# Attention and product-key scores on quarters of the array, a GpSimd subtraction with one wide exponential, and stages that end with one barrier less

### What is the reference?

```python
# L0 attention: quantised projections, 16 heads of 16, 64 context tokens per batch
scores = einsum('bhnd,bhld->bhnl', q, k) / sqrt(16) + mask
o = einsum('bhnl,bhld->bhnd', softmax(scores), v)

# L0 feed-forward: product keys, 4 heads, two halves of 64, 128 keys each
sim1 = einsum('bthd,hkd->bthk', q1, keys[:, :, 0, :])
sim2 = einsum('bthd,hkd->bthk', q2, keys[:, :, 1, :])
# top 8 of each, the top 8 of their 64 sums choose and weigh the experts

# L3 attention: gated, with a key mask
attn = einsum('blhd,bmhd->bhlm', q, k) * 16 ** -0.5
attn = where(memory_mask[:, None, None, :], attn, -inf)
attn = nan_to_num(softmax(attn, axis=-1), nan=0.0)
out = sigmoid(x @ wg.T) * (einsum('bhlm,bmhd->blhd', attn, v) @ wo.T)
```

### Which lines change?

In both attention stages `km` holds four masks of two heads each instead of eight of one, and each score matmul works on one half of the contraction rows and one half of the columns, 256 wide; the heads come out in another order. In the product-key stage the two key halves are multiplied separately, each on half of the contraction rows, and the block-diagonal `bdk` with its clearing is gone. In the key-masked stage GpSimd subtracts the row maxima from the whole group, VectorE no longer negates them, and ScalarE takes one exponential of 1024 columns instead of 16 of 64. The block that cleared a stage's semaphores is gone; GpSimd clears them at the start of the following stage.

```diff
@@ -62,6 +62,18 @@
         self.bank = [ctx.enter_context(nc.psum_tensor(f"bank{i}", [P, 512], FP32)) for i in range(8)]
+        self.stale = []
+    def clear_stale(self, pool):
+        for sems, ctx in self.stale:
+            for s in sems:
+                pool.sem_clear(s)
+    def release_stale(self):
+        for sems, ctx in self.stale:
+            ctx.close()
+        self.stale = []
...
@@ -81,16 +93,13 @@
     def sem(self, name):
-        s = self.ctx.enter_context(self.nc.semaphore(f"{self.name}_{name}"))
+        s = self.sem_ctx.enter_context(self.nc.semaphore(f"{self.name}_{name}"))
         self.sems.append(s)
     def close(self):
-        with self.nc.Block() as block:
-            @block.gpsimd
-            def _(pool):
-                for s in self.sems:
-                    pool.sem_clear(s)
+        self.core.stale.append((self.sems, self.sem_ctx))
         self.ctx.close()
...
@@ -1191,24 +1204,25 @@
     def scores_pe(pe, t, par, g):
-        for n in range(2):
-            u = S0 + 2 * g + n
-            pe.wait_ge(in_emptied, t * NIN + Q0 + 2)
-            in_free(pe, t, u)
-            for k in range(2):
-                h = 2 * n + k
-                i = nc.tensor.matmul(in_bank(par, u)[:, k * 256:(k + 1) * 256], qT[:, h, g * P:(g + 1) * P], bdk[:, h, :],
+        u = S0 + 2 * g
+        pe.wait_ge(in_emptied, t * NIN + u)
+        pe.sem_inc(passed, 1)
+        for h in range(NH):
+            for s in range(2):
+                half = slice(64 * s, 64 * s + 64)
+                i = nc.tensor.matmul(in_bank(par, u + s)[:, h * P:(h + 1) * P], qT[half, h, g * P:(g + 1) * P], keys[half, h, :],
                                      start=True, stop=True)
-            i.then_inc(in_filled, 1)
+                if h == NH - 1:
+                    i.then_inc(in_filled, 1)
             act.wait_ge(picked, (t - 1) * PG + g + 1)
-        for n in range(2):
-            u = S0 + 2 * g + n
-            in_wait(act, t, u)
-            nc.scalar.activation(sims[:, g, 2 * n:2 * n + 2, :].rearrange("p h k -> p (h k)"), in_bank(par, u)[:],
+        for s in range(2):
+            u = S0 + 2 * g + s
+            in_wait(act, t, S0 + 2 * g + 1)
+            nc.scalar.activation(sims[:, g, s, :, :].rearrange("p h k -> p (h k)"), in_bank(par, u)[:],
                                  ACT.Copy).then_inc(in_emptied, 1)
...
@@ -1224,16 +1238,16 @@
         for b in range(NB):
-            i = nc.scalar.activation(tab[g][h][:, b * P:(b + 1) * P], sims[:, g, h, P:2 * P], ACT.Identity,
-                                     bias=sims[:, g, h, b:b + 1])
+            i = nc.scalar.activation(tab[g][h][:, b * P:(b + 1) * P], sims[:, g, 1, h, :], ACT.Identity,
+                                     bias=sims[:, g, 0, h, b:b + 1])
         i.then_inc(sum_act, 1)
         nc.gpsimd.tensor_tensor(out=tab[g][h][:].rearrange("p (a b) -> p a b", b=P),
-                                in0=sims[:, g, h, P:2 * P].unsqueeze(1).broadcast_to([P, NB, P]),
-                                in1=sims[:, g, h, 0:NB].unsqueeze(2).broadcast_to([P, NB, P]), op=ALU.add).then_inc(sum_pool, 1)
+                                in0=sims[:, g, 1, h, :].unsqueeze(1).broadcast_to([P, NB, P]),
+                                in1=sims[:, g, 0, h, 0:NB].unsqueeze(2).broadcast_to([P, NB, P]), op=ALU.add).then_inc(sum_pool, 1)
...
@@ -2175,7 +2191,9 @@
     kT = sb("kT", [P, C, UNIT])
-    km = [sb(f"km{i}", [P, C, BU, H8, S]) for i in range(2)]
+    H4 = H8 // 2
+    hmask4, hmask4_made = sb("hmask4", [P, H4]), sem("hmask4_made")
+    km = [sb(f"km{i}", [P, C, BU, H4, S]) for i in range(2)]
     KM_ACT, KM_DVE = ((0,), (1,)) if quant else ((), (0, 1))
...
@@ -2344,10 +2367,12 @@
         act.wait_ge(emptied[KEYS % 2], t * 3 + KEYS // 2 + 1)
+        if is_int(t, 0):
+            act.wait_ge(hmask4_made, 1)
         for c in KM_ACT:
-            for h in range(half * H8 // 2, (half + 1) * H8 // 2):
+            for h in range(half * H4 // 2, (half + 1) * H4 // 2):
                 i = nc.scalar.activation(km[par][:, c, :, h, :], kT[:, c, :].rearrange("p (b k) -> p b k", k=S), ACT.Copy,
-                                         scale=hmask[:, h:h + 1])
+                                         scale=hmask4[:, h:h + 1])
             if half:
...
@@ -2357,11 +2382,11 @@
         if is_int(t, 0):
-            dve.wait_ge(weights_in, n_in)
+            dve.wait_ge(hmask4_made, 1)
         for c in chunks:
             nc.vector.tensor_tensor(out=km[par][:, c, :, :, :],
-                                    in0=kT[:, c, :].rearrange("p (b k) -> p b k", k=S).unsqueeze(2).broadcast_to([P, BU, H8, S]),
-                                    in1=hmask[:].unsqueeze(1).unsqueeze(3).broadcast_to([P, BU, H8, S]),
+                                    in0=kT[:, c, :].rearrange("p (b k) -> p b k", k=S).unsqueeze(2).broadcast_to([P, BU, H4, S]),
+                                    in1=hmask4[:].unsqueeze(1).unsqueeze(3).broadcast_to([P, BU, H4, S]),
                                     op=ALU.mult).then_inc(km_dve, 1)
...
@@ -2513,11 +2538,15 @@
             pe.wait_ge(km_dve, (t + 1) * len(KM_DVE))
+        if g == 0 or not quant:
+            pe.sem_inc(passed, 1)
         for c in range(C):
-            for b in range(2):
-                i = nc.tensor.matmul(SB[g][c][64 * b:64 * b + 64, :], qT[par][:, c, (2 * g + b) * S:(2 * g + b + 1) * S],
-                                     km[par][:, c, 2 * g + b, :, :].rearrange("p h k -> p (h k)"), start=not quant, stop=(not quant or b == 1),
-                                     skip_group_check=True)
+            for r, b in ((0, 0), (1, 1), (0, 1), (1, 0)):
+                rows = slice(64 * r, 64 * r + 64)
+                i = nc.tensor.matmul(SB[g][r][64 * b:64 * b + 64, c * H4 * S:(c + 1) * H4 * S],
+                                     qT[par][rows, c, (2 * g + b) * S:(2 * g + b + 1) * S],
+                                     km[par][rows, c, 2 * g + b, :, :].rearrange("p h k -> p (h k)"), start=not quant,
+                                     stop=(not quant or c == C - 1), skip_group_check=True)
         i.then_inc(scored, 1)
...
@@ -2535,27 +2564,37 @@
         if quant:
-            for c in range(C):
-                i = nc.vector.tensor_reduce(out=nmax[:, g, c * H8:(c + 1) * H8], in_=SB[g][c][:].rearrange("p (h k) -> p h k", k=S),
+            for r in range(2):
+                i = nc.vector.tensor_reduce(out=nmax[:, g, r * H8:(r + 1) * H8], in_=SB[g][r][:].rearrange("p (h k) -> p h k", k=S),
                                             axis=AX.X, op=ALU.max)
                 dve.wait_ge(pT_ready, n - 1)
-            for c in range(C):
-                i = nc.vector.tensor_tensor(out=pr[g][:, c * H8:(c + 1) * H8, :], in0=SB[g][c][:].rearrange("p (h k) -> p h k", k=S),
+            for r in range(2):
+                i = nc.vector.tensor_tensor(out=pr[g][:, r * H8:(r + 1) * H8, :], in0=SB[g][r][:].rearrange("p (h k) -> p h k", k=S),
                                             in1=neg[par][:, g, :].unsqueeze(1).broadcast_to([P, H8, S]), op=ALU.add)
             dve.wait_ge(s_read, n + 1)
-            nc.vector.tensor_reduce(out=nmax[:, g, :], in_=pr[g][:], axis=AX.X, op=ALU.max).then_inc(soft_chain.sem, 1)
+            nc.vector.tensor_reduce(out=nmax[:, g, :], in_=pr[g][:], axis=AX.X, op=ALU.max).then_inc(m_ready, 1)
+            return
         dve.wait_ge(soft_chain.sem, soft_chain.next())
+    def shift_pool(pool, t, g):
+        pool.wait_ge(m_ready, t * GU + g + 1)
+        nc.gpsimd.tensor_tensor(out=pr[g][:], in0=pr[g][:], in1=nmax[:, g, :].unsqueeze(2).broadcast_to([P, NH, S]),
+                                op=ALU.subtract).then_inc(below_max, 1)
     def exp_act(act, t, g):
+        if not quant:
+            act.wait_ge(below_max, t * GU + g + 1)
+            nc.scalar.activation(pr[g][:].rearrange("p h k -> p (h k)"), pr[g][:].rearrange("p h k -> p (h k)"), ACT.Exp).then_inc(e_ready, 1)
+            return
         act.wait_ge(m_ready, t * GU + g + 1)
-        for h in range(NH):
-            s_ = SB[g][h // H8][:, (h % H8) * S:(h % H8 + 1) * S] if quant else pr[g][:, h, :]
-            i = nc.scalar.activation(pr[g][:, h, :], s_, ACT.Exp, bias=nmax[:, g, h:h + 1])
+        for s in range(NH):
+            s_ = SB[g][s // H8][:, (s % H8) * S:(s % H8 + 1) * S]
+            i = nc.scalar.activation(pr[g][:, s, :], s_, ACT.Exp, bias=nmax[:, g, s:s + 1])
         i.then_inc(e_ready, 1)
...
@@ -2582,9 +2621,10 @@
         pe.wait_ge(emptied[V0 % 2], t * 3 + V0 // 2 + 1)
-        for p in range(NH // 2):
+        for s in range(NH // 2):
+            p = pair_of(s)
             for b in range(2):
-                i = nc.tensor.matmul(OB[g][64 * b:64 * b + 64, p * 2 * HV:(p + 1) * 2 * HV], pT[:, p, 64 * b:64 * b + 64],
+                i = nc.tensor.matmul(OB[g][64 * b:64 * b + 64, p * 2 * HV:(p + 1) * 2 * HV], pT[:, s, 64 * b:64 * b + 64],
```

(34 more changed lines are left out.)

### What did one profiled run look like?

One profiled execution on the slowest core, in us unless ns is written; L12 is line 12 of the kernel. 1 busy time (PEld: TensorE's weight loads), 2 busy tenths in 40 slices (PEclk: granted clock), 3 DMA queues, 4 the chain that ended last, 5 costly groups with the idle time before them and its releaser, 6 DMA issues. The chain is left out here.

```text
span 4469.0 us, 75168 instructions
## 1 busy us (share of the span) xinstructions
PE 3938.7 (88%) x25479; PEld 3286.7 (74%) x25480; DVE 2667.5 (60%) x6005; ACT 2026.6 (45%) x5275; POOL 901.0 (20%) x742
## 2 busy tenths in 40 slices
PE   6885999999999886999999999699989997887791
PEld 4554899999776774788888888588878886665771
DVE  6886998998577227555555555444443334776633
ACT  6885666666322433444434443333333334665140
POOL 1112323233100432000000000122223331000245
PEclk9997999999998996999999999899999998998695
DMA  2001000000001005111111111422232221001244
GB/s 69 15 15 45 1 1 1 0 0 1 22 21 50 1 6 177 46 41 38 40 39 35 39 39 39 111 70 69 69 99 73 75 70 36 15 12 41 92 135 130
DMA packets 149039, 209.51 MB, mean 47 GB/s; under 512 B 20593, under 2 KB 87953, under 8 KB 148369
## 3 DMA queue, kind: packets, MB, share of 16 engines
q1 hardware_dynamic: 141888, 187.14, 13.7%
q0 software_dynamic: 6864, 18.75, 1.5%
HBM read 178.18 MB, written 27.66 MB: 46 GB/s over the span
## 5 line engine op out<-in xcount | busy, mean ns | idle before, releaser
L1227 ACT ACTIVATE peer_tab<-peer_sims 128x128 f32<-128x128 f32 x1024 | 305.7, 393 | 0.0
L1234 POOL TENSOR_TENSOR peer_tab<-peer_sims 128x2048 f32<-128x2048 f32 x64 | 246.3, 3868 | 289.2 <-ACT peer_sims L1211 260.0
L1282 DVE SCALAR_TENSOR_TENSOR peer_tab<-peer_tab,peer_th 128x2048 f32<-128x2048 f32 x128 | 298.3, 2373 | 2.6 <-ACT peer_tab L1227 2.3
L1299 PE MATMUL bank<-ident,peer_tab 128*128 128x128 f32 x2048 | 247.8, 275 | 24.6 <-DVE peer_tab L1282 24.6
L1299 PEld LDWEIGHTS bank<-ident,peer_tab 128*128 128x128 f32 x2048 | 234.5, 142 | 37.9 <-DVE peer_tab L1282 25.4
L1349 PE MATMUL bank<-peer_wd,peer_hh 128*128 128x256 f32 x1024 | 242.0, 379 | 1.3 <-DVE peer_hh L1340 1.3
L1322 PE MATMUL bank<-peer_hT,peer_wg 128*128 128x256 f32 x1024 | 242.7, 380 | 0.0
L640 DVE TENSOR_TENSOR moe2a_b<-moe2a_a,moe2a_spread 128x512 f32<-128x512 f32 x104 | 78.7, 757 | 236.2 <-ACT moe2a_a L614 233.2
L1322 PEld LDWEIGHTS bank<-peer_hT,peer_wg 128*128 128x128 f32 x1024 | 195.1, 191 | 26.6
L640 DVE TENSOR_TENSOR moe2b_b<-moe2b_a,moe2b_spread 128x512 f32<-128x512 f32 x96 | 68.0, 708 | 233.3 <-ACT moe2b_a L614 232.9
L1349 PEld LDWEIGHTS bank<-peer_wd,peer_hh 128*128 128x128 f32 x1024 | 188.2, 190 | 24.2 <-DVE peer_hh L1340 1.9
(11 more groups left out here) (503 smaller groups left out, 11191.6 us busy)
## 6 DMA issues: line engine op xcount, KB each, us to landing
mha_wo<-mha_wo SPq DMA_DIRECT2D x128, 256.0 KB, 2.7
moe2b_spread<-moe_shares SPq DMA_DIRECT2D x48, 256.0 KB, 3.1
moe2a_spread<-moe_shares SPq DMA_DIRECT2D x40, 256.0 KB, 3.3
m_y_rows<-moe_y SPq DMA_DIRECT2D x79, 128.0 KB, 1.7
att_ctxT<-in_ctxT_dram SPq DMA_DIRECT2D x32, 256.0 KB, 2.7
lin_ctxT<-in_ctxT_dram SPq DMA_DIRECT2D x16, 256.0 KB, 2.7
mem_ctxT<-in_ctxT_dram SPq DMA_DIRECT2D x16, 256.0 KB, 2.8
mem_ctx<-in_ctx_dram SPq DMA_DIRECT2D x16, 256.0 KB, 3.2
```

Of the source, the lines that this page charges most:

```text
L1227: i = nc.scalar.activation(tab[g][h][:, b * P:(b + 1) * P], sims[:, g, h, P:2 * P], ACT.Identity, bias=sims[:, g, h, b:b + 1])
L1234: nc.gpsimd.tensor_tensor(out=tab[g][h][:].rearrange("p (a b) -> p a b", b=P), in0=sims[:, g, h, P:2 * P].unsqueeze(1).broadcast_to([P, NB ...
L1282: nc.vector.scalar_tensor_tensor(out=tab[g][h][:], in0=tab[g][h][:], scalar=th[:, g, h:h + 1], in1=tab[g][h][:], op0=ALU.is_ge, op1=ALU.mu ...
L1299: i = nc.tensor.matmul(TB[n % 2][:, j * P:(j + 1) * P], tab[g][h][:, blk * P:(blk + 1) * P], core.ident[:], start=(j == 0 and h == 0), sto ...
```

### How fast was the old version?

| what | us |
| --- | --- |
| median of 3 runs (lowest, highest) | 4469.21 (4468.95, 4474.68) |
| the profiled execution, its own time | 4470.75 |
| its span | 4469.0 |
| quantised attention, 112 to 335: busy TensorE, VectorE, ScalarE, GpSimd | 186.86, 185.10, 194.65, 28.22 of 223 |
| product keys, 1000 to 1150: the same | 149.67, 135.84, 95.99, 47.14 of 150 |
| key-masked attention, 3850 to 3900: the same | 44.77, 37.02, 35.25, 3.65 of 50 |
| key-masked attention, period of one unit (3887.86 to 3973.68 is four) | 21.45 |
| last operation of the quantised attention to first of product keys (366.50 to 369.49) | 2.99 |
| VectorE, `past` (L1255, 128x32), shortest and median of 32 | 0.181, 3.470 |

### Did it help?

The edit saved 1.5% of the run time.

The changed kernel takes 4401.77 us (median of 4 runs, 4398.69 to 4410.25); the kernel before took 4471.94 us in its 4 runs. The ratio is 0.9846, with a 95% interval of 0.9829 to 0.9863.

What follows compares the result with a forecast made beforehand. It took the quantised attention as busy over 80% on three engines, the product keys as held by TensorE, the key-masked attention as a VectorE-TensorE chain; 22 + 29 + 22 + 7 = 80 us less gave 4390 us, range 4340 to 4435.

Steps and rivals of the forecast that it cites:

- quarters of the array overlap: Scores of both attention stages: quarters of TensorE's array run together as halves do, so a group's scores cost about 1 us instead of 1.94.
- The quantised attention was forecast at 22 us: Quantised attention: TensorE sheds about 2 us per unit, ScalarE 1.8, VectorE 1.1; counted 1.4 us for each of 16 units.
- The key-masked attention was forecast at 29 us: Key-masked attention: half a spread (1.1 us) and about 1 us of scores leave its chain; counted 1.8 us per unit.
- a slower VectorE: Key-masked attention: VectorE may be slowed while GpSimd runs its subtraction of about 2 us, so only 1.8 us per unit is counted.
- its unlikely case: Quarters do not overlap, weight loads cost 1 us per group, VectorE stalls behind the subtraction: about 4500 us; slower 0.05.
- The exponential: Key-masked attention: exponentials of 3.92 us become one of about 1 us behind a GpSimd subtraction; path only some 1 us shorter.
- the path that ends last: Key-masked attention: the path through subtraction and exponential, some 1 us shorter, was said not to be the one ending last.
- The product keys were forecast at 22 us: Product-key stage: 16 score passes per tile, 3.8 us, would halve; 30 us over 16 tiles, 22 counted as VectorE is 90% busy.
- The joins were forecast at 7 us: Ends of the stages: one barrier less at each, 7 us in all.

### Why was the prediction right on the sum and wrong on its terms?

The forecast was 4390 us (4340 to 4435), 80 us less than before. Measured were 4401.77 us, about 70 us less, within the range. The largest cause of the gain is the scores of the quantised attention on quarters of TensorE's array. A group's scores fell from 1.94 us at full clock (3.23 where the clock was at its lower level for most of the time) to 1.09, and the stage from 363.9 to 334.8 us. With scores and spreads put back to the old form, in both attention stages, the quantised one was at 363.4 us again, and with the score matmuls alone issued twice at 356.2, where a steady unit of 256 rows took 20.38 us (20.49 before, 18.74 after the change).

- **That quarters of the array overlap** was concluded from two halves overlapping, and it was right: sixteen passes of 256 columns took 1.09 us, 68 ns each, where one on the whole array takes 236 ns.
- **The quantised attention was forecast at 22 us and gave 29.1.** The mechanism was right and the size short. The forecast sized TensorE's saving from scores at full clock, 2 us per unit; in the kernel before the granted clock was 0.59 over one group's scores of a unit, after a wait, and they took 3.23 us. On the mean a group's scores fell from 2.49 to 1.29 us, 2.4 us per unit. With ScalarE's spread of the keys done twice the stage took only 3.0 us more, hardly more than it varies by between kernels that have it alike (333.1 to 337.2 us), and with VectorE's done twice 8.9, so the order of the engines by busy time (ScalarE first) did not tell which one held it.
- **The key-masked attention was forecast at 29 us and gave 5.8: this step failed.** The shorter scores and spreads did give 23.6 us there, measured with the old softmax kept (376.3 to 352.7 us). The new softmax took 17.7 us of them back. GpSimd's subtraction runs for 1.90 us, and VectorE's update of x, which reads two operands in SBUF, stands until it ends: 1.79 us in place of 0.425, twice per unit. For one of a unit's two groups TensorE then waits for x before the weighted values, 3.28 us where it had waited 2.10 before; for the other it is still at its projections. With half the subtraction, 1.04 us, the update took 0.93 and that wait was 2.6; with none, 0.425 and 1.4 to 1.5. The forecast counted a slower VectorE at only about 0.3 us per unit and kept the full stall for its unlikely case; the update lost 2.7 us per unit, and with the old softmax put back a steady unit was 1.8 us shorter (20.31 in place of 22.14). A steady unit was even longer than in the kernel before (21.62): the stage is 5.8 us shorter because its first three units, while the pipeline fills, took 52.8 us in place of 61.0, and no run shows by what. A row of the kernel before showed such a stall already: a small VectorE operation of the product keys took 3.47 us beside GpSimd's table sums and 0.18 otherwise.
- The Trainium skill, page "SBUF — State Buffer", section "SBUF: two separate sides", says that VectorE and GpSimd share one pair of ports, which the first to start keeps for its whole instruction, and that a VectorE operation with two SBUF inputs needs it against a GpSimd operation that reads SBUF. The traces agree for the long instructions: the update ended 0.28 us behind the subtraction at either length, and a VectorE addition of PSUM to x in a feed-forward stage took its usual 0.68 us though it started 0.40 us into a GpSimd subtraction of 1.29. One pair differs: a 128x2 multiplication with two operands in SBUF kept its 0.16 us within a 0.70 us power of 128x2 on GpSimd, which reads SBUF too.
- **The exponential** became 1.06 us from 3.92, as forecast, and was said not to be the path that ends last. With the stall present that was so. No run has the wide exponential without a stall. With the subtraction taken out and the 16 exponentials put back, the next wait was on them: TensorE waited 1.58 us for copies that queue behind them on ScalarE, and a unit took 20.3 us.
- **The clock was lower with the subtraction.** The mean granted clock over 3700 to 3980 us was 0.90 in the changed kernel, 0.91 with half the subtraction and 0.98 with the old softmax; how much of the 17.7 us is the clock's no run separates. After the wait for x the weighted values took 1.50 us, where they take 1.13 at full clock.
- **The product keys were forecast at 22 us and gave 10.8.** That TensorE limits this stage was right; that the scores would halve was not. From block start to block start a group's scores took 1.73 us before and 1.09 after the change (16 passes of 128 columns), and 0.1 us was lost ahead of them and 0.1 in the matmuls that follow (2.00 us in place of 1.89). That saves 0.44 us per group, 14 us in 32 groups, where the forecast had 30 and counted 22. Some 3.5 us of it went again: behind each tile's query projections TensorE now runs into a wait for VectorE, and these two blocks of matmuls took 5.49 us in place of 5.27. The stage also ends at 1199 us in the kernel before and not at about 1150, which the forecast's count of 16 tiles does not use. The Trainium skill, page "TensorEngine Tiling (Array Packing)", section "Tiling Modes", says that a change of the tiling mode drains TensorE. The 0.1 us on either side of the scores fits this, but TensorE loses about as much on either side of that wait, where no mode changes, and the changed kernel also increments a semaphore ahead of each group's scores; no run separates these.
- **The joins were forecast at 7 us and gave 14.1.** Five of the nine lost 2.0 to 2.9 us each, as the first from 2.99 to 0.42; one lost 1.4 and the others changed by under 0.5 us.
- **The other stages were 8.8 us shorter together**, which nothing in the forecast covers. They are not rewritten, and in six variants of the changed kernel, which all have the shorter joins, they took 2847.8 to 2855.6 us together, against 2854.5 before and 2845.7 after the change. The 8.8 us are no more than they vary by, and no run credits them to the change.

So the sum came out in part by luck: two terms were too small by 14 us and two too large by 34, and 9 us came from stages outside it. Without these 9 us the time would have been near 4410 us, still within the range.

### What carries over to other kernels?

Before work is moved to GpSimd, list VectorE's instructions that will run beside it. In this kernel the update of x, with two operands in SBUF, stopped until GpSimd's long instruction ended, and so did a 128x32 comparison with one (3.47 us in place of 0.18), so the price is what is left of GpSimd's instruction, not a share of it. If one of them lies on the chain, give it an operand in PSUM, move it, or leave the work where it was; here the kernel with the old softmax took 4386.6 us against 4401.8. To find which engine holds a stage with three busy engines, double the work of one at a time; the busy shares did not tell.

### What did the runs show of the hardware that was not expected?

- VectorE's stalled update shows as one long instruction of 1.79 us, not as idle time, so the views of waits name VectorE's x, and not GpSimd, as what TensorE waits for.
- Not every pair of instructions collides. VectorE's search for the eight largest of 128 columns kept its 0.28 us beside the same table sums of GpSimd that hold the 128x32 comparison up. An addition with one operand in PSUM, two of them in a row, took its 0.68 us each beside a GpSimd subtraction with both operands in SBUF:

```profile
3321.77 1.29 DVE L710 TENSOR_TENSOR x<-bank,x 128x512 f32<-128x512 f32 x2 [0.67 <-PE bank L578]
3321.98 1.29 POOL L639 TENSOR_TENSOR moe2b_hh_lo<-moe2b_hh,moe2b_hh_hi 128x512 fp32r<-128x512 f32 x1 [3.00 <-ACT moe2b_hh_hi L630]
```
